# A new order of all engines' work for the last groups, with 216 instead of 120 idle products

## What was changed

The `closing` list of every engine is put in another order, and some waits ahead of the products are dropped, added or moved. The work that counts is the same. In TensorE's list there are 216 idle products in place of 120. The cut diff shows SyncE's list, the last part of TensorE's, and the last part of VectorE's; the lists of ScalarE and GpSimd follow the same order, and the parts for groups 2 to 6 that are left out swap neighbours in the same way.

```diff
@@ -363,22 +363,22 @@
                 load_x(ga, 0)
 
             def closing():
+                load_x(6, 1)
                 stack_x(5, 1)
                 store(2)
-                load_x(6, 1)
-                load_experts(3)
                 load_x(7, 0)
                 stack_x(6, 0)
+                load_experts(3)
                 stack_x(6, 1)
-                store(3)
+                load_experts(4)
                 load_x(7, 1)
                 stack_x(7, 0)
-                load_experts(4)
+                store(3)
                 stack_x(7, 1)
+                load_experts(5)
                 store(4)
-                load_experts(5)
+                load_experts(6)
                 store(5)
-                load_experts(6)
                 load_experts(7)
                 store(6)
...
@@ -1166,115 +1162,117 @@
                 pe.wait_ge(ns[1]["z"], 31)
                 turn(1, 32, 1)
                 e_transposes(5)
+                spread(1, 32, 1)
                 pe.wait_ge(s_h0l, 16 * NG)
                 idle_products(2)
-                spread(1, 32, 1)
                 attend(5)
-                mlp2(6, 2)
                 pe.wait_ge(ns[1]["z"], 32)
                 var(2, 15)
+                mlp2(6, 2)
                 pe.wait_ge(s_g2, 26)
                 mlp2(6, 3)
+                idle_products(2)
                 x2_transposes(5)
                 turn(2, 15)
+                pe.wait_ge(s_g2, 28)
+                f_transposes(6)
                 spread(2, 15)
+                mlp3(6)
                 ffn_in(5)
-                mlp3(6)
-                f_transposes(6)
                 conv2(7, 1)
+                ffn_layer(5, 0)
                 total(6)
-                ffn_layer(5, 0)
+                var(2, 16)
+                idle_products(4)
                 cumsum(6)
-                idle_products(4)
-                var(2, 16)
+                ffn_layer(5, 1)
+                turn(2, 16)
                 shares(6)
                 idle_products(2)
+                spread(2, 16)
                 pool(6)
-                turn(2, 16)
+                var(4, 7, blocks=2)
+                idle_products(12)
+                turn(4, 7)
+                ffn_out(5)
+                spread(4, 7, blocks=2)
+                conv3(7)
+                idle_products(4)
+                var(3, 8)
+                x_transposes(6)
+                idle_products(4)
+                queries(6)
+                turn(3, 8)
                 idle_products(2)
-                var(4, 7, blocks=2)
-                spread(2, 16)
-                idle_products(2)
-                ffn_layer(5, 1)
-                turn(4, 7)
-                idle_products(2)
-                spread(4, 7, blocks=2)
-                ffn_out(5)
-                conv3(7)
-                idle_products(2)
-                pe.wait_ge(s_res, 6)
-                x_transposes(6)
-                var(3, 8)
-                queries(6)
-                idle_products(4)
-                turn(3, 8)
-                scores(6)
                 spread(3, 8)
                 idle_products(2)
+                scores(6)
+                idle_products(12)
                 mlp1(7, 0)
-                values(6)
+                idle_products(2)
                 mlp1(7, 1)
-                idle_products(4)
+                idle_products(8)
                 pe.wait_ge(s_g1, 29)
                 mlp1(7, 2)
                 idle_products(2)
                 pe.wait_ge(s_g1, 30)
                 mlp1(7, 3)
-                idle_products(6)
+                idle_products(12)
+                values(6)
                 mlp2(7, 0)
-                idle_products(4)
+                idle_products(2)
                 mlp2(7, 1)
-                e_transposes(6)
-                idle_products(4)
-                attend(6)
+                pe.wait_ge(s_g2, 29)
                 mlp2(7, 2)
                 pe.wait_ge(s_g2, 30)
                 mlp2(7, 3)
-                x2_transposes(6)
-                ffn_in(6)
-                idle_products(2)
+                e_transposes(6)
+                idle_products(4)
                 pe.wait_ge(s_g2, 32)
                 f_transposes(7)
+                attend(6)
                 mlp3(7)
-                idle_products(2)
-                ffn_layer(6, 0)
+                idle_products(8)
                 total(7)
                 idle_products(4)
                 cumsum(7)
+                idle_products(8)
+                shares(7)
+                x2_transposes(6)
+                pool(7)
+                ffn_in(6)
+                var(4, 8, blocks=2)
+                idle_products(2)
+                ffn_layer(6, 0)
+                turn(4, 8)
+                idle_products(2)
+                spread(4, 8, blocks=2)
                 ffn_layer(6, 1)
-                shares(7)
+                idle_products(4)
+                ffn_out(6)
+                pe.wait_ge(s_res, 7)
+                x_transposes(7)
                 idle_products(2)
-                pool(7)
+                queries(7)
                 idle_products(4)
-                var(4, 8, blocks=2)
-                idle_products(8)
-                turn(4, 8)
-                spread(4, 8, blocks=2)
-                idle_products(8)
-                ffn_out(6)
-                idle_products(4)
-                x_transposes(7)
-                idle_products(4)
-                queries(7)
-                idle_products(2)
                 scores(7)
-                idle_products(2)
+                idle_products(28)
                 pe.wait_ge(s_s, 8)
                 values(7)
-                idle_products(6)
+                idle_products(48)
                 e_transposes(7)
                 attend(7)
-                idle_products(12)
+                idle_products(14)
                 x2_transposes(7)
+                idle_products(4)
+                ffn_in(7)
                 idle_products(2)
-                ffn_in(7)
-                idle_products(4)
                 ffn_layer(7, 0)
                 idle_products(4)
                 ffn_layer(7, 1)
                 idle_products(4)
                 ffn_out(7)
-                idle_products(4)
+                idle_products(2)
 
             opening()
...
@@ -2467,47 +2465,47 @@
                 centre_f(6)
                 sigmoid(6)
                 normalise(6)
+                eps(2, 16)
                 overs(6)
-                eps(2, 16)
                 copy_shares(6)
+                norm(2, 16)
                 eps(4, 7, blocks=2)
-                norm(2, 16)
+                result(5)
                 norm(4, 7, cols=GB * TN)
                 ln1_stats(6)
                 ln1_apply(6)
-                result(5)
                 eps(3, 8)
                 norm(3, 8)
                 topk(6, 0)
                 topk(6, 1)
                 topk(6, 2)
+                low1(7, 0)
+                low1(7, 1)
                 topk(6, 3)
-                low1(7, 0)
-                topk(6, 4)
-                low1(7, 1)
-                topk(6, 5)
                 low1(7, 2)
                 low1(7, 3)
+                topk(6, 4)
+                topk(6, 5)
                 topk(6, 6)
                 topk(6, 7)
                 mask(6)
-                add_attn(6)
-                ln2_stats(6)
                 sum_g2(7, 0)
-                ln2_apply(6)
                 sum_g2(7, 1)
                 sum_g2(7, 2)
                 sum_g2(7, 3)
                 centre_f(7)
+                add_attn(6)
                 sigmoid(7)
+                ln2_stats(6)
                 normalise(7)
                 overs(7)
+                ln2_apply(6)
                 copy_shares(7)
                 eps(4, 8, blocks=2)
                 norm(4, 8, cols=GB * TN)
                 ln1_stats(7)
...
```

More of the change, by code:

```diff
@@ L824, in closing @@
                 mlp1(3, 0)
+                mlp1(3, 1)
                 quad_form(5, 1)
-                mlp1(3, 1)
-                values(2)
+                conv0(5, 0, 0)
                 pe.wait_ge(s_g1, 13)
                 mlp1(3, 2)
-                pe.wait_ge(ns[1]["z"], 18)
-                var(1, 19)
-                conv0(5, 0, 0)
                 pe.wait_ge(s_quadx, 12)
                 conv0(5, 0, 1)
-                conv1(4, 1, 1, range(4, 8))
+                var(1, 19)
                 pe.wait_ge(s_g1, 14)
                 mlp1(3, 3)
+                conv1(4, 1, 1, range(4, 8))
+                turn(1, 19)
+                conv2(4, 0)
                 pe.wait_ge(s_h0l, 81)
                 conv0(5, 0, 2)
-                turn(1, 19)
-                conv2(4, 0)
                 pe.wait_ge(s_h0l, 82)
                 conv0(5, 0, 3)
-                pe.wait_ge(ns[1]["rt"], 19)
+                values(2)
                 var(1, 20, 1)
@@ L924, in closing @@
                 var(3, 5)
-                pe.wait_ge(ns[1]["z"], 21)
-                turn(1, 22, 1)
```

(134 more changed lines are left out.)

463 lines of the change are left out of this document (229 added, 234 removed).

## The computation

```python
def _L0_tok_ref(x, ...):                    # 128 channels
    h = relu(cnorm(conv(h, conv0, stride 5)))   # then conv1 (4), conv2 (2), conv3 (2): 128 steps
    ...
    f = transpose(h)
    z = gelu(gelu(f @ w1 + b1) @ w2 + b2)   # width 512
    imp = sigmoid(z @ w3 + b3) + TEMP
    imp = imp / sum(imp) * (T / 2)
    cs = cumsum(imp)
    ...                                     # shares wmat from cs
    pooled = einsum('btn,btc->bnc', wmat, f)
    return relu(cnorm(transpose(pooled)))
h = _L0_tok_ref(x, ...)
# attention: scores below the 64th largest of 128 are set to 0 before the softmax
h = h + attention(layernorm(h))
h = h + routed_ffn(layernorm(h))            # input layer, 2 expert layers, output layer
```

## Baseline

| | us |
|---|---|
| median of three runs | 777.4 |
| the profiled execution's own time | 775.93 |
| its span in the trace | 774.1 |
| PE busy | 705.8 (91%) |
| DVE, ACT, POOL busy | 464.8, 352.8, 307.1 |
| mean granted clock of TensorE | 0.956 |

### Its profile

One profiled execution on the slowest core, in us unless ns is written; L12 is line 12 of the kernel. 1 busy time (PEld: TensorE's weight loads), 2 busy tenths in 40 slices (PEclk: granted clock), 3 DMA queues, 4 the chain that ended last, 5 costly groups with the idle time before them and its releaser, 6 DMA issues. The chain is left out here.

```text
span 774.1 us, 11610 instructions
## 1 busy us (share of the span) xinstructions
PE 705.8 (91%) x3681; PEld 564.3 (73%) x3681; DVE 464.8 (60%) x1724; ACT 352.8 (46%) x661; POOL 307.1 (40%) x528
## 2 busy tenths in 40 slices
PE   4587889999999999999999999999999999989918
PEld 2465667777888888888888878787778787767616
DVE  4745435365698359845994588646863494384271
ACT  1322425544557355645564556454553545335211
POOL 2214353732565255524543462544261544420100
PEclk9996879999999999999999999999899999989969
DMA  6100221302010021012100120002100200010200
GB/s 192 47 22 13 80 92 55 100 1 87 6 39 10 30 63 39 0 38 63 39 1 29 32 77 1 29 1 59 41 20 10 63 2 1 17 45 1 62 0 8
DMA packets 26861, 29.27 MB, mean 38 GB/s; under 512 B 7936, under 2 KB 20656, under 8 KB 26544
## 3 DMA queue, kind: packets, MB, share of 16 engines
q1 hardware_dynamic: 26679, 28.35, 12.4%
q10 hardware_dynamic: 121, 0.18, 0.1%
HBM read 16.59 MB, written 3.28 MB: 26 GB/s over the span
## 5 line engine op out<-in xcount | busy, mean ns | idle before, releaser
L396 PE MATMUL pA<-h,wch 128*128 128x512 f32 x704 | 235.1, 416 | 1.5 <-POOL h L2541 1.4
L396 PEld LDWEIGHTS pA<-h,wch 128*128 128x128 f32 x704 | 134.3, 197 | 33.2 <-issue 2.3
L396 PE MATMUL pA<-h,wcl 128*128 128x512 f32 x352 | 142.9, 406 | 0.0
L2537 POOL TENSOR_TENSOR rstd<-vare,cst 128x4 f32<-128x4 f32 x64 | 63.9, 998 | 183.3 <-DVE vare L1931 183.3
L1924 DVE SCALAR_TENSOR_TENSOR h<-pZ,h 128x512 fp32r<-128x512 f32 x122 | 82.3, 686 | 66.9 <-ACT h L1288 66.8
L1288 ACT ACTIVATE h<-pZ 128x512 fp32r<-128x512 f32 x122 | 69.9, 591 | 80.9 <-PE pZ L396 73.9
L396 PEld LDWEIGHTS pA<-h,wcl 128*128 128x128 f32 x352 | 68.7, 195 | 17.0
L1288 ACT ACTIVATE gelus<-pM,vec 128x512 f32<-128x512 f32 x64 | 44.0, 687 | 77.8 <-PE pM L396 66.7
L1288 ACT ACTIVATE y<-pA,cen 128x512 f32<-128x512 f32 x56 | 38.4, 686 | 86.1 <-PE pA L396 74.8
L2541 POOL TENSOR_SCALAR h<-y 128x512 fp32r<-128x512 f32 x48 | 32.1, 669 | 102.5 <-ACT y L1288 102.4
L2570 POOL TENSOR_TENSOR h<-y,h 128x512 fp32r<-128x512 f32 x48 | 60.4, 1260 | 2.4
(11 more groups left out here) (204 smaller groups left out, 1274.5 us busy)
## 6 DMA issues: line engine op xcount, KB each, us to landing
wr<-sums SPq DMA_DIRECT2D x64, 128.0 KB, 2.0
xst<-xh SPq DMA_DIRECT2D x62, 66.0 KB
xt<-in_x SPq DMA_DIRECT2D x16, 176.0 KB
xst<-xl SPq DMA_DIRECT2D x32, 66.0 KB
wr<-in_wr SPq DMA_DIRECT2D x2, 1024.0 KB, 5.5
sums<-wr SPq DMA_DIRECT2D x2, 1024.0 KB, 4.7
xst<-xh SPq DMA_DIRECT2D x31, 44.0 KB
gelus<-in_wconv SPq DMA_DIRECT2D x1, 1024.0 KB, 8.2
```

The lines of the kernel that those rows point to most:

```text
L396: return nc.tensor.matmul(out, lhs, rhs, start=start, stop=stop)
L2537: return G.tensor_tensor(out, in_, cst[:, HALF:HALF + in_.shape[1]], ALU.pow)
```

## On the chip

New time over old: 1.0081, so slower.

The kernel after took 785.9 us (median of 20 runs) against 779.7 us for the kernel before (20 runs). The ratio is 1.0081, with an interval of 1.0054 to 1.0108. The forecast was 773.4 us, between 766 and 781, which is 4.0 us less than the 777.4 us it started from; the medians differ by 6.2 us the other way.

The account below looks back on a forecast made before the run. Behind about 670 us, the latency of group 7's chain (MLP to feed-forward net) was taken to set the end; 777.4 - 3 (MLP) - 1.3 (attention) + 0.4 (top-k fit) - 0.1 (smaller tail shifts) = 773.4 us, between 766 and 781.

Parts of the forecast that it names:

- Swapped neighbours can win or lose only a few short waits there: Up to about 670 us, where TensorE is nearly always busy: reordering neighbours counted as zero, give or take 3 us.
- The MLP of group 7: Group 7's MLP, first product to third layer: most of group 6's work moves behind it, net -3 us.
- The late start of 2 us: Group 7's first MLP products may start about 2 us later, behind twelve idle products at turn(4, 7) and twelve at mlp1.
- The attention product stays at full speed: Group 7's attention after its softmax: 28 and 48 idle products fill the 14.8 us wait and hold the clock, -1.3 us.
- The 76 products: Idle products during VectorE's top-k for group 7: with the values product need 18.7 us, softmax comes after 18.3: +0.4 us.
- The strongest way to the other side: Clock halves while the 76 idle products run; they need some 36 us, delay wanted transposes, kernel about 793 us.
- milder form: Late idle products ahead of conv3(7) and mlp1(7, 0) cost 5 us with nothing won back: 782 us.

## Looking back

### Why the prediction was wrong

The main cause of the loss is the new order of the closing lists ahead of mlp1(7, 0), the first MLP product of the last group: TensorE reaches that product later than in the old order. With that part put back as before and the rest of the change kept, the kernel took 775.8 us, ratio 0.9965 (0.9929 to 1.0000). With that part new and the rest as before it took 789.8 us, ratio 1.0133 (1.0090 to 1.0176). The change as a whole gave 1.0081 (1.0054 to 1.0108), and 1.0114 (1.0076 to 1.0152) when it was measured again. Most of the loss begins in the first part of the lists: counted from the third MLP layer of group 2, the kernel before reached mlp1(7, 0) after 354.7 us, the kernel after took 363.4, and with the old order in that first part alone it took 356.4. The kernel after was profiled twice; where two numbers are given below they are those two.

**"Swapped neighbours can win or lose only a few short waits there; I count that as zero, give or take 3 us."** This is the step that failed: the prediction set the part ahead of 670 us to zero, and that part lost 10.3 us in one profile and 16.5 in the other. From the third MLP layer of group 2 to group 6's scores the kernel before takes 349.4 us, and the two profiles of the kernel after 359.7 and 365.9. Stretch by stretch:

- To the third layer of group 3 it takes 82.9 us in place of 79.3. The new list asks for conv0(5, 0, 0) right behind the Gram product, and the stacked input lands 1.9 us later. Then TensorE waits 1.45 us for l2x(2), the normed rows of group 2 for its feed-forward net, which VectorE delivers late: its new order first waits 1.46 us for ScalarE, and the four instructions take 2.47 us in place of 0.86. The kernel before has neither wait, and the two make 3.4 of the 3.6 us. With the old order put back in this part alone both were gone, and the stretch took 79.8 us.
- To the third layer of group 6 it takes 248.2 us in place of 245.0, with the clock at half for 17.0 us in place of 10.2. TensorE is hardly ever idle here, so by estimate such time costs about half of itself: 3.4 us. With the old order in the first part alone, and the new one in this stretch, it took 244.4 us with 10.2 us at half clock. So in that profile the new order of this stretch cost nothing by itself; its loss is the clock's, and goes with the first part. How the first part brings those falls isn't shown.
- To group 6's scores it takes 28.7 us in place of 25.1. There are 30 idle products in this stretch in place of 18, which at 0.235 us each is 2.8 us, but neither end of the stretch has quite the same work on either side in both lists, and with 16 of the products taken away the time did not fall (1.0104 against 1.0114): TensorE waited 1.55 us for the norm's spread in their place, and the clock fell to 0.58 of full speed in the stretch behind. What makes up these 3.6 us is open.
- In the second profile the first and third stretch are 3.1 us longer each. In each the clock was at half for 6.8 us, behind a wait that the new order makes: right behind the one for the stacked input (377 us), and about 2 us behind the one of 1.7 us for l2x(5) (659 us).

So the new waits cost twice: the wait itself in each of the six profiles that have the new first part, and in three of the six a fall of the clock behind it as well.

**The MLP of group 7: its third layer 5 us sooner after its first products, less a start 2 us later, net -3 us.** The first half was right: 23.5 us in place of 28.7. The late start of 2 us was a guess in the right direction and too small. The first products came 6.2 us later in the first profile, though the closing part began 2.4 us sooner there. But that was inherited from the part ahead: from conv3(7) to mlp1(7, 0) both kernels take 12.8 us. The twelve idle products ahead of mlp1(7, 0) stand where the kernel before waited 3.2 us for GpSimd. What the prediction left out is the other side of moving group 6's work: it now stands between the third layer and group 7's scores, which took 22.9 us in the second profile in place of 21.4, so 1.5 of the 5 us were given back.

**The attention product stays at full speed: -1.3 us.** Right in mechanism, and 0.9 us in size. It took 1.08 us against 1.94, and from the transposes of group 7's softmax to the end all seven profiled executions with the new last part, experiments included, take 21.2 to 21.3 us, against 22.1.

**The 76 products nearly fit into VectorE's top-k: +0.4 us.** They fit, and the 0.4 us did not show. From group 7's scores to the transposes of its softmax it took 19.2 us in the second profile, as before, and 20.1 in the first, whose scores ran at half clock. The strongest way to the other side, the clock falling while these products run, did not come: 48 of them took 11.2 us, 0.23 each. Its milder form, late idle products that cost 5 us and give 782 us, came near in number only: with 28 of them taken away, the twelve ahead of mlp1(7, 0) among them, the ratio stayed at 1.0112 (1.0061 to 1.0163).

So from mlp1(7, 0) on the change did most of what it should. Without the late start the forecast for this part comes to -6 us; the second profile has -4.6 (86.8 us against 91.4), and the kernel with the old order kept ahead has -2.9 (88.5). The prediction did not see that this can also be lost there. In the first profile the clock fell at 724 us, behind some 5 us of mostly narrow products (256, 128, 64 and 1 columns) in which TensorE had no wait, and it stayed at half for 20 us. With ten wide idle products between them the clock stayed full, and the stretch from group 6's scores to the transposes of group 7's softmax took 71.4 us in place of 77.5. But the second profile of the unchanged kernel had the same narrow products at full clock and took 69.2 us there, so they don't bring the fall each time, and filling them did not lower the time (ratio 1.0116).

The profiles show why one execution can't settle the size of such a change: up to group 6's scores the same lists gave 10.3 us more than before in one execution and 16.5 in the next, by where the clock fell. The Trainium skill, page "TensorE: Matmul & The Clock Gate", Part 1, says that the window in which the chip judges TensorE's activity runs free and doesn't begin anew with the kernel; the two profiles, with falls at 437 and 724 us in one and at 377, 534 and 660 in the other, are in line with that, though no run here shows the mechanism itself.

What stays open: how much device time the old order of the first part alone gives back (ten runs gave a median 2.2 us below the kernel after, and the interval of the ratio is wide), and what sets the way in which one execution of the same lists runs.

### What to carry to other kernels

Where one engine is hardly ever idle, a new order of its list is not free: look for each moved item at when its input is ready in the old trace, for if the item now stands ahead of that moment the wait is paid in full. Look also at the engine that makes the input: a new order of its list can make the input late though it is asked for no sooner. A wait can bring more than itself: here a wait of 1.9 us was followed in three profiles of six by 6.8 us at half clock, which cost another 3.1 us. Swap the two halves of a large reordering against the old one before arguing on any of its details; here that overturned what the first profile suggested.

### What the runs showed of the hardware

**A busy TensorE can lose its clock.** In the kernel after it was busy for 3.97 of the 4 us ahead of 724 us, and the clock went to half all the same; most of its products were narrow. It was back at full speed at 744.7 us, as a row of 28 wide idle products began. In the second profile of the same kernel the same products ran at full clock.

**VectorE's small instructions stretch beside GpSimd's.** The waits for l2x come from this in part. In the kernel before, the four instructions that write l2x(5) take 0.86 us, in the kernel after 3.11, with GpSimd's instruction on 128x512 (the low part of a convolution's input) running beside them. VectorE and then GpSimd, after:

```profile
651.98 3.11 DVE L2020 SCALAR_TENSOR_TENSOR l2x<-ha,mv,lr 128x64 f32<-128x64 f32 x4
```

```profile
651.61 1.51 POOL L2568 TENSOR_TENSOR h<-y,h 128x512 fp32r<-128x512 f32 x1
...
653.79 1.22 POOL L2568 TENSOR_TENSOR h<-y,h 128x512 fp32r<-128x512 f32 x1
```

The four instructions of the kernel after one by one (duration in ns, minimum, median and maximum):

```profile
L2020 DVE SCALAR_TENSOR_TENSOR l2x<-ha,mv,lr x4: 272/924/1217, 652.0 to 653.9; 128x64 f32<-128x64 f32 x4
```

And before, where GpSimd works on a tile of 128x4:

```profile
647.67 0.86 DVE L2022 SCALAR_TENSOR_TENSOR l2x<-ha,mv,lr 128x64 f32<-128x64 f32 x4
```

```profile
647.54 1.08 POOL L2537 TENSOR_TENSOR rstd<-vare,cst 128x4 f32<-128x4 f32 x1
```

The longest of the four took 1.217 us, about as long as GpSimd's instruction of 1.22 us, and the shortest 0.272 us. The Trainium skill, page "GPSIMD Engine Reference", section 1 (Specifications), says that GpSimd shares its way to SBUF with VectorE and that they contend where VectorE's instruction has two inputs from SBUF, which l2x has (ha and lr). The trace agrees. It does so a second time for l2x(2): 2.47 us beside such an instruction in the kernel after, 0.86 us with the old order in that part, where GpSimd worked on tiles of 128x4. No run took GpSimd's work away to isolate it. A new order thus moves not only waits but also durations.
